# LSTM stage of a graph network: 256 steps written out, one projection matmul per step, three-way split by ScalarE copies and TensorE subtraction

### What does this kernel compute?

```python
def _lstm(x, W_ih, W_hh, b_ih, b_hh):            # x: 1 x 6250 x 256, normalised rows
    x_proj = jnp.einsum('btd,gd->btg', x, W_ih) + b_ih + b_hh
    ...
    def step(carry, xp):
        h, c = carry
        gates = xp + h @ W_hh.T
        i, f, g, o = jnp.split(gates, 4, axis=-1)
        c = jax.nn.sigmoid(f) * c + jax.nn.sigmoid(i) * jnp.tanh(g)
        h = jax.nn.sigmoid(o) * jnp.tanh(c)
        return ((h, c), h)
```

### Which lines change?

All 128 steps of a block, and so 256 steps of the outer loop's body, are written out. Position `u` in a block is then a constant, and every engine can have a piece of other work after a chosen step. A chunk's work is spread over 11 steps, and chunks follow each other every 14 steps: TensorE does two matmuls with `W_ih` (now scaled in advance), one with a row of biases, and, after ScalarE has copied the sum into the first bfloat16 part, a matmul with minus the identity that takes this part off the sum in PSUM; the second part goes the same way, and the third is a copy. GpSimd takes no part in the split. VectorE writes the states of a block into one of two buffers `h_rows`, and GpSimd copies a finished block into `hist`.

```diff
-    def run(e, t0, u0, times, r, step):
-        with e.Fori(0, times) as i:
-            for j in range(U):
-                step(t0 + (i * U + j), i * U + (u0 + j), r)
...
+    def all_blocks(e, step, aside, begin):
+        aside(0, 0, None)
+        with e.Fori(0, NB // 2) as i:
+            for r in range(2):
+                b = i * 2 + r
+                begin(b, r)
+                for u in range(P):
+                    step(b, u, r)
+                    aside(i * 2 + (r + 1), 1 - r, u)
+        begin(NB - 1, 0)
+        for u in range(LAST):
+            step(NB - 1, u, 0)
...
+    AT_X, FIRST, EVERY = 4, 8, 14
+    def chunk_at(u):
+        n, k = divmod(u - FIRST, EVERY)
+        return (n, k) if 0 <= n < GATES else (None, None)
...
# ScalarE
-    s.activation(xf[n % 2][:, :], bPr[n % 2][:, 0:P], ACT.Identity,
-                 scale=W_SCALE, bias=bias[:, n:n + 1]).then_inc(l5_xf, 1)
+    def part(b, r, n, j):
+        e.wait_ge(l5_left, parts(b, n, j + 1))
+        s.activation(xp[r][:, j, :, n], bPr[n % 2][:, 0:P], ACT.Copy).then_inc(l5_xp, 1)
+    # in aside: u == AT_X + 1: across(b); k in (4, 7, 10): part(b, r, n, (k - 4) // 3)
# GpSimd
-    for j in range(2):
-        c.up(g.tensor_copy(xp[r][:, j, :, n], x_))
-        e.wait_ge(c.sem, c.now)
-        c.up(g.tensor_tensor(x_, x_, xp[r][:, j, :, n], ALU.subtract))
-        stand(e, c.sem, c.now)
-    g.tensor_copy(xp[r][:, 2, :, n], x_).then_inc(l5_xp, 1)
+    def keep(b, r, n):
+        stand(e, h_kept, b * P + n)
+        g.tensor_copy(hist[:, bass.ds(b * P, n), :], h_rows[r][:, 0:n, :]).then_inc(l5_hist, 1)
# TensorE
-    xp[r][:, :, bass.ds(u, 1), n * KD:(n + 1) * KD].rearrange("p j t h -> p j (t h)"),
+    xp[r][:, :, u, n * KD:(n + 1) * KD], start=True, stop=False, skip_group_check=True)
...
-    for k in range(KD):
-        ins = m(bPr[n % 2][:, 0:P], wih[:, k, n, :], xnT[:, k * P:(k + 1) * P], start=k == 0, stop=k == KD - 1)
+    if k == 0:
+        if n >= 2:
+            e.wait_ge(l5_xp, parts(b, n - 2, 3))
+        m(out, wih[:, 0, n, :], xnT[:, 0:P], start=True, stop=False, skip_group_check=True)
+    elif k == 1:
+        m(out, wih[:, 1, n, :], xnT[:, P:2 * P], start=False, stop=False, skip_group_check=True)
+    elif k == 2:
+        m(out, bias_row[0:1, n, :], ones_row[0:1, :], start=False, stop=False, skip_group_check=True).then_inc(l5_left, 1)
+    else:
+        j = k - 3
+        e.wait_ge(l5_xp, parts(b, n, j + 1))
+        m(out, minus_b[:, :], xp[r][:, j, :, n], start=False, stop=j == 1, skip_group_check=True).then_inc(l5_left, 1)
+    # in aside: k in (0, 1, 2, 5, 8): project(b, r, n, (0, 1, 2, 5, 8).index(k))
# VectorE
-    hcol = hist[:, bass.ds(t, 1), :].rearrange("p t k -> p (t k)")
+    hcol = h_rows[r][:, u, :]
```

More of the change, by code:

```diff
@@ L716, in build @@
             ident_b = sb("ident_b", [P, P], BF16, ctx=st)
-            bias = sb("bias", [P, GATES], ctx=st)
-            bias2 = sb("bias2", [P, GATES], ctx=st)
+            bias2 = sb("bias2", [1, GATES, P], ctx=st)
             xb = sb("xb5", [P, D], ctx=st)
@@ L722, in build @@
             xnT = sb("xnT5", [P, D], ctx=st)
-            xf = [sb(f"xf{q}", [P, P], ctx=st) for q in range(2)]
+            minus_b = sb("minus_b", [P, P], BF16, ctx=st)
+            bias_row = sb("bias_row", [1, GATES, P], ctx=st)
+            ones_row = sb("ones_row", [1, P], ctx=st)
+            h_rows = [sb(f"h_rows{r}", [P, P, KD], ctx=st) for r in range(2)]
             xp = [sb(f"xp{r}", [P, 3, P, GATES], BF16, ctx=st) for r in range(2)]
@@ L744, in build @@
             l5_proj = sem("l5_proj")
-            l5_xf = sem("l5_xf")
+            l5_left = sem("l5_left")
+            l5_hist = sem("l5_hist")
             l5_xp = sem("l5_xp")
@@ L756, in build @@
             bG, bX, bPr = pb[0:4], pb[6], [pb[4], pb[5]]
-            U = 8
-            PHASES = [2, 2, 2, 2, 2, 2, 1, 1, 1, 1]
-            assert sum(PHASES) * U == P and len(PHASES) == GATES + 2
-            def run(e, t0, u0, times, r, step):
-                with e.Fori(0, times) as i:
-                    for j in range(U):
-                        step(t0 + (i * U + j), i * U + (u0 + j), r)
[L768 to L788, removed]
+            def all_blocks(e, step, aside, begin):
+                aside(0, 0, None)
                 with e.Fori(0, NB // 2) as i:
@@ L791, in all_blocks, with parts @@
                         b = i * 2 + r
[L792 to L797, removed]
-            assert NB % 2 == 1
[L801 to L806, removed]
+                        begin(b, r)
[5 more added lines that the diff above has]
+                    step(NB - 1, u, 0)
+            assert NB % 2 == 1
+            AT_X, FIRST, EVERY = 4, 8, 14
+            def chunk_at(u):
+                n, k = divmod(u - FIRST, EVERY)
+                return (n, k) if 0 <= n < GATES else (None, None)
+            def parts(b, n, j):
+                return (b * GATES + n) * 3 + j
             with nc.Block() as block:
@@ L812, in _ @@
                     e.dma_start(wih[:, :, :, :].rearrange("p k g m -> p (k g m)"), W_ih).then_inc(l5_w, 16)
-                    e.dma_start(bias[:, :], b_ih).then_inc(l5_w, 16)
-                    e.dma_start(bias2[:, :], b_hh).then_inc(l5_w, 16)
+                    e.dma_start(bias_row[:, :, :].rearrange("o g p -> o (g p)"), b_ih.rearrange("(o n) -> o n", o=1)).then_inc(l5_w, 16)
+                    e.dma_start(bias2[:, :, :].rearrange("o g p -> o (g p)"), b_hh.rearrange("(o n) -> o n", o=1)).then_inc(l5_w, 16)
                     e.wait_ge(l5_w, 64)
@@ L822, in _, with step @@
                     e.wait_ge(l5_scaled, 1)
-                    def step(t, u, r):
+                    def step(b, u, r):
+                        t = b * P + u
                         e.wait_ge(summed[0], t + 1)
@@ L834, in step, with across, aside @@
                         s.activation(tan_c[:, :], scan_out[:, :, 1], ACT.Tanh).then_inc(tanh_cell, 1)
-                    def begin(b):
+                    def across(b):
                         e.wait_ge(l5_xT, b + 1)
                         s.activation(xnT[:, :], bX[:, 0:D], ACT.Copy).then_inc(l5_xnT, 1)
[L840 to L843, removed]
-                        s.activation(xf[n % 2][:, :], bPr[n % 2][:, 0:P], ACT.Identity,
-                                     scale=W_SCALE, bias=bias[:, n:n + 1]).then_inc(l5_xf, 1)
-                    all_blocks(e, step, begin, chunk, lambda b: None)
+                    def part(b, r, n, j):
+                        e.wait_ge(l5_left, parts(b, n, j + 1))
+                        s.activation(xp[r][:, j, :, n], bPr[n % 2][:, 0:P], ACT.Copy).then_inc(l5_xp, 1)
+                    def aside(b, r, u):
+                        if u is None:
+                            across(b)
+                            for n in range(GATES):
+                                for j in range(3):
+                                    part(b, r, n, j)
+                        elif u == AT_X + 1:
+                            across(b)
+                        else:
+                            n, k = chunk_at(u)
+                            if k in (4, 7, 10):
+                                part(b, r, n, (k - 4) // 3)
+                    all_blocks(e, step, aside, lambda b, r: None)
                 @block.gpsimd
@@ L851, in _, with begin @@
                     c = Count(l5_pool)
-                    def begin(b):
-                        if not is_first(b, 0, 1):
+                    def begin(b, first):
+                        if not first:
                             stand(e, l5_xT, b)
@@ L860, in begin @@
                         g.tensor_scalar(xn[:, :], xb[:, :], xstat[:, 0:1], xstat[:, 2:3], ALU.subtract, ALU.mult).then_inc(l5_xn, 1)
-                    def chunk(b, n):
-                        x_, r = xf[n % 2][:, :], b_buffer[0]
-                        stand(e, l5_xf, chunks(b, n + 1))
-                        for j in range(2):
-                            c.up(g.tensor_copy(xp[r][:, j, :, n], x_))
-                            e.wait_ge(c.sem, c.now)
-                            c.up(g.tensor_tensor(x_, x_, xp[r][:, j, :, n], ALU.subtract))
-                            stand(e, c.sem, c.now)
-                        g.tensor_copy(xp[r][:, 2, :, n], x_).then_inc(l5_xp, 1)
[L873 to L879, removed]
+                    def keep(b, r, n):
+                        stand(e, h_kept, b * P + n)
+                        g.tensor_copy(hist[:, bass.ds(b * P, n), :], h_rows[r][:, 0:n, :]).then_inc(l5_hist, 1)
                     e.wait_ge(l5_sqrt, 1)
-                    prepare(0, 0)
-                    per = 1 + 4 * GATES
+                    begin(0, True)
                     with e.Fori(0, NB // 2) as i:
-                        c.enter(i, 2 * per)
+                        c.enter(i, 2)
                         for r in range(2):
-                            prepare(i * 2 + (r + 1), 1 - r)
+                            begin(i * 2 + (r + 1), False)
```

(56 more changed lines are left out.)

### Where does the old version spend its time?

The page is one execution under the profiler, slowest core; times in us unless marked ns, Lnnn a source line. Parts: engine busy times, 40 slices in busy tenths (PEclk is TensorE's granted clock), DMA queues, the critical chain, the costliest instruction groups (busy, mean ns, idle before and its releaser), DMA issues. The chain is left out here.

```text
span 21190.6 us, 686037 instructions
## 1 busy us (share of the span) xinstructions
PE 14213.9 (67%) x239911; PEld 10989.5 (52%) x240014; DVE 11356.0 (54%) x66806; ACT 6535.0 (31%) x36185; POOL 4827.2 (23%) x6858
## 2 busy tenths in 40 slices
PE   0201777775777777777777777777777773556999
PEld 0100334554666666666666666666666662333344
DVE  7201666665666666666666666666666665443222
ACT  0002772112333333333333333333333331001111
POOL 1555665551111111111111111111111101660000
PEclk9999997665555555555555555555555556667999
DMA  0000002220000000000000000000000001231000
GB/s 21 12 1 4 1 1 57 71 71 16 2 2 2 2 2 2 2 2 2 2 2 2 2 2 2 2 2 2 2 2 2 2 1 35 89 89 23 4 3 4
DMA packets 176375, 290.70 MB, mean 14 GB/s; under 512 B 88242, under 2 KB 118286, under 8 KB 173966
## 3 DMA queue, kind: packets, MB, share of 16 engines
q0 software_dynamic: 131664, 225.03, 4.2%
q1 hardware_dynamic: 42814, 40.21, 0.6%
HBM read 242.27 MB, written 22.75 MB: 13 GB/s over the span
## 5 line engine op out<-in xcount | busy, mean ns | idle before, releaser
L910 PE MATMUL bank<-xp,ident_b 128*128 (+1 forms) x25000 | 3084.3, 187 | 2654.3 <-DVE gate_in L968 2534.5
L896 PE MATMUL bank<-h_parts,w_lo 128*128 128x1 f16 x100000 | 4518.6, 166 | 453.0 <-DVE h_parts L980 439.2
L968 DVE TENSOR_REDUCE gate_in<-bank 128x2 f32<-128x10 f32 x25000 | 3371.5, 166 | 2567.2 <-PE bank L902 2561.9
L902 PE MATMUL bank<-h_parts,w_hi 128*128 128x2 f16 x100000 | 4207.4, 166 | 7.0 <-DVE h_parts L983 5.3
L910 PEld LDWEIGHTS bank<-xp,ident_b 128*128 128x128 bf16 x25000 | 2266.7, 106 | 3500.0 <-issue 2527.3
L896 PEld LDWEIGHTS bank<-h_parts,w_lo 128*128 128x128 f16 x100000 | 3640.7, 105 | 602.8 <-DVE h_parts L980 574.6
L902 PEld LDWEIGHTS bank<-h_parts,w_hi 128*128 128x128 f16 x100000 | 3633.7, 104 | 14.4 <-DVE h_parts L983 7.4
L826 ACT ACTIVATE sig_f<-gate_in 128x2 f32<-128x2 f32 x6250 | 1271.4, 203 | 6645.8 <-DVE gate_in L968 6645.8
L867 POOL CAST xp<-xf 128x128 bf16<-128x128 f32 x784 | 593.0, 756 | 10718.9 <-ACT xf L844 10653.3
L980 DVE TENSOR_TENSOR h_parts<-sig_o,tan_c 128x2 f16<-128x2 f32 x6250 | 1076.0, 172 | 1686.1 <-ACT tan_c L834 1686.1
L516 PE MATMUL bank<-diag,ones 128*128 128x512 f32 x1664 | 904.4, 626 | 1442.9 <-ACT diag L502 1434.0
(11 more groups left out here) (263 smaller groups left out, 15999.0 us busy)
## 6 DMA issues: line engine op xcount, KB each, us to landing
ar_e<-ar_table,ar_idx POOLq DMA_INDIRECT x832, 2.3
rows<-gat_table,gat_idx POOLq DMA_INDIRECT x832, 2.8
fe<-feat_table,f_idx POOLq DMA_INDIRECT x832, 2.7
sorted_edges<-stage POOLq DMA_INDIRECT x782, 2.1
gat_table<-hrow SPq DMA_DIRECT2D x49, 130.0 KB, 1.8
feat_table<-B SPq DMA_DIRECT2D x1, 6272.0 KB, 19.7
X<-in_x SPq DMA_DIRECT2D x1, 6144.0 KB
out<-X SPq DMA_DIRECT2D x12, 512.0 KB
```

Source lines behind the costliest of these rows:

```text
L896: m(bG[n][:, h * SUMS:h * SUMS + 1], w_lo[:, k, n * KD + h, :], h_parts[:, k, 0:1], start=False, stop=False, skip_group_check=True)
L902: ins = m(bG[n][:, h * SUMS:h * SUMS + 2], w_hi[:, k, n * KD + h, :], h_parts[:, k, :], start=False, stop=k == KD - 1, skip_group_check=True)
L910: m(bG[n][:, 0:KD * SUMS].rearrange("p (h c) -> p c h", c=SUMS)[:, 2:SUMS, :], ident_b[:, :], xp[r][:, :, bass.ds(u, 1), n * KD:(n + 1) * ...
L968: v.tensor_reduce(gate_in[:, n, :], bG[n][:, 0:KD * SUMS].rearrange("p (h c) -> p h c", c=SUMS), AX.X, ALU.add).then_inc(summed[n], 1)
```

### How long did it take before?

| what | before |
| --- | --- |
| time, median of 3 runs (lowest, highest) | 21192.33 us (21186.77, 21193.25) |
| the profiled execution's span | 21190.6 us |
| the LSTM's 6250 steps | from 5044.5 us to about 17,454.4 us (last tanh) |
| TensorE busy, matmuls (whole span) | 14213.9 us (67%) |
| VectorE busy | 11356.0 us (54%) |
| ScalarE busy | 6535.0 us (31%) |
| GpSimd busy | 4827.2 us (23%) |
| granted TensorE clock in a stretch of the stage (8000 to 8536 us) | 0.50 |
| ScalarE's copy of a chunk out of PSUM (L844) | 0.37 us each |
| instruction queue q8, whole span | 1211 packets, 19.84 MB |

### What happened to the run time?

New time over old: 0.989, so faster.

| | before | after |
| --- | --- | --- |
| time, median | 21189.55 us | 20954.24 us |
| ratio, 95% interval | | 0.989 (0.9876 to 0.9904) |
| one pass of the outer loop, 256 steps, seam to seam | 508.46 us | 499.58 us |
| first sigmoid of the stage | 5045.71 us | 5034.07 us |
| instruction queue q8, whole span | 19.84 MB | 30.52 MB |

The account below looks back on a forecast made before the run. It took the LSTM stage to be bound by a chain of 1.93 us steps that no engine fills; 190 + 60 + 12 - 30 - 15 made about 220 us less, so 20,970 us, range 20,790 to 21,120.

Parts of the forecast that it names:

- the 0.054 us above it: LSTM stage: mean step 1.985 us against 1.93 us undisturbed, about 340 us over the stage that the change can reach.
- 12 were forecast: Preparation of the first block, ahead of the steps: 10 to 15 us shorter, entered in the sum as 12.
- GpSimd's term: Steps after each projection chunk, lengthened by GpSimd's three-way split: 0.5 us, eight times a block, 49 blocks, about 190 us saved.
- The loops' term: Ends of the 8-step loops in the LSTM stage: some 60 us in all, estimated from what is left, would go.
- The projection's term: One projection matmul added in about 40 steps of each block, in TensorE's wait at a step's end: 30 us cost.
- GpSimd's remaining work: GpSimd's copy of a block's history and its normalisation keep a little of the disturbance: 15 us cost.
- The seams: Seam of the outer loop: 3.4 us extra in each of 24 passes, 80 us, stays as it is.
- The other side: Written-out code brought in too slowly, 3.4 us wait every 32 steps: 660 us more, about 21,630 us; slower 0.09.

### Why was the prediction right?

**The main cause.** Of the 235 us, some 145 came from taking the three-way split off GpSimd. Its subtractions read SBUF at the moments when VectorE multiplied two SBUF operands for the recurrence, and VectorE's product waited: 0.30 and 0.40 us in place of 0.16. Leaving the split out alone, with the loops as they were, made the kernel 172 us faster, 30 us of it in the preparation of the first block. Putting the same five operations back into the new kernel, on tiles that nobody reads, cost nearly all again (21147.74 us). Five memsets in their place cost next to nothing (20963.29 us, 236 us under before), so it is the reading.

**What bounds the stage.** It was said that a step is a chain of 1.93 us that no engine fills, and that only the 0.054 us above it could be won. Right: plain steps are 1.93 us before and after, at the same granted clock of 0.50.

**Where the time went.** Added up over all steps of the two traces, the time above 1.933 us a step was:

| steps | before | after |
| --- | --- | --- |
| the two steps behind each projection chunk | 154 us | 0 |
| the step that holds the chunk's matmuls in a bunch | 26 us | 0 |
| the 23 seams | 80 us | 85 us |
| all others: loop ends, short waits of VectorE, GpSimd's other work | 67 us | 17 us |

That is 224 us, and the first sigmoid came 11.6 us earlier (12 were forecast): 236 us, where the medians differ by 235.

**GpSimd's term, 190 us, was too large.** The prediction took 0.5 us for three long steps behind each of 392 chunks; the three steps that it read, 2.07, 2.15 and 2.19 us, are 0.62 us over in all. The step that failed is the count of the third, 2.19 us: GpSimd had nothing to do in it. VectorE's scan came 0.24 us late there, and such a wait stands three steps behind only two of the sixteen chunks of a pass. The two others, 0.14 and 0.22 us over, make 0.36 x 384 = 138 us (the first block's eight chunks come ahead of the steps); measured are the 154 us of the table, some 9 us of them GpSimd's normalisation of rows, which follows a chunk at once in one step a pass. The run without the split measured 142 us in the stage (172 less 30).

**The loops' term, 60 us, was about right, but only with luck.** Writing the steps out alone gave 15 us, an interval that holds no change. Fourteen short waits of VectorE a pass had come in place of the loop ends and of five such waits. They lay 128, 256 or 384 instructions apart, counted in the order of VectorE's code: with 12 instructions a step, each boundary met the 4th, 8th or 12th, and the 8th (the scan) and the 12th (the second part of the state) are on the chain. Three idle memsets ahead of the loop moved the boundaries to the 1st, 5th and 9th, and 15 us became 77 us, 60 us of it in the steps of the table's last row. In the kernel after a step has 11 instructions on VectorE, the boundaries wander through the step, and only two steps a pass are hit by 0.24 us, 12 us in all. The waits of VectorE in one pass of the kernel after, those ahead of its scan:

```profile
DVE scan_out L987 <- ACT scan_by L810: 0.4, 2, 0.2
```

None of this was in the prediction. Open is why a boundary shows at some operations only: by the same count two more fall on the last product of the state in the kernel after, and with the three memsets a third of them falls on the 5th instruction, also a product on the chain, and the traces show no wait at either.

The Trainium skill, Runtime: NRT & Kernel Launch, section Instruction fetch mechanics, has code refilled in blocks of 256 instructions, at a cost that is mostly hidden. The waits here came at steps of 128 and were hidden or not by where they fell; the measurement decides. That fetching the code is what VectorE waits for, no run here shows.

**The projection's term had the wrong sign.** 30 us were allowed for one matmul in about 40 steps of a block. The steps with such a matmul are 1.93 to 1.97 us, while the bunch of before cost 0.07 us sixteen times a pass, 26 us over the stage, and that went.

**The rest.** GpSimd's remaining work lengthens one step a pass by 0.15 us, 4 us (15 were forecast). The seams were to stay as they were and grew by 5 us. So 190 us were forecast for GpSimd's split and 154 measured, -30 for the projection and +26 measured, 45 for the loops less GpSimd's remaining work and 50 measured. The first two errors, 36 us too much and 56 too little, partly cancelled, and that the sum came out only 15 us off the forecast of 220 is in part luck.

**The other side**, code that comes in too slowly, with a wait of 3.4 us every 32 steps, did not happen: the code grew from 19.84 to 30.52 MB, and the dearest case run, the written-out steps with the badly placed boundaries, lost 3 us a pass.

### What carries over to other kernels?

In a chain bound by latency, look for the steps that are longer than the plain one and ask which engine was busy in just those: an engine off the chain can lengthen an operation on it through the memory they share. Work in which GpSimd reads SBUF belongs where VectorE has no operation with two SBUF inputs to do, or on another engine. After writing a loop out, compare the steps once more: where the boundaries of an engine's code fall in a step can eat the gain (15 us in place of 77 here), and a few idle instructions move them.

### What did the runs show of the hardware that was not expected?

- Three one-column memsets, run once, made a kernel of 21,185 us 62 us faster, by moving VectorE's code by three instructions.
- GpSimd's subtraction held VectorE's product until about 0.38 us after its start (with the split put back on tiles that nobody reads, 10035.95 to 10036.49, less the product's own 0.16 us). A cast reads SBUF too, but the product that began 0.31 us after the cast's start went through in 0.16 us, with the cast shown as lasting 0.75 us. A product that began 0.01 us after a cast took 0.30 us (10289.77 us, kernel before). So not the whole shown span of a GpSimd operation shuts VectorE out. The Trainium skill, SBUF — State Buffer, section SBUF: two separate sides, has whichever of the two starts first keep the shared pair of ports for the whole instruction; the cast's row does not show that, and the measurement decides.
- TensorE's four weight loads for the input's projection took 0.48 us with the step's position computed and 0.19 us with it constant, and the step stayed at 1.93 us. Writing the steps out alone, which makes the position constant, brought the same 0.19 us. TensorE's timeline of the kernel before:

```profile
10006.08 0.48 PEld L910 LDWEIGHTS bank<-xp,ident_b 128*128 128x128 bf16 x4 [0.52 <-issue]
```

and of the kernel after:

```profile
10005.88 0.19 PEld L888 LDWEIGHTS bank<-xp,ident_b 128*128 128x128 bf16 x4 [0.43 <-DVE gate_in L978]
```

The time saved turned into a wait for the new state: TensorE's idle time ahead of the matmuls with the low part of the weights rose from 453.0 to 1674.1 us.
